# Reordering the five instruction streams of a software-pipelined transformer block with FP4 rounding

**Profiler page.** How to read it: one execution, slowest core, us unless ns; L and a number is a source line. 1 busy time by engine, 2 the same in 40 slices (tenths; PEclk the granted TensorE clock), 3 DMA queues, 4 the chain that set the end, 5 groups by cost and what they waited for, 6 DMA issues and landing times.

```text
span 478.1 us, 7279 instructions
## 1 busy us (share of the span) xinstructions
PE 436.8 (91%) x2449; PEld 263.9 (55%) x2449; DVE 390.3 (82%) x1137; ACT 305.5 (64%) x694; POOL 310.7 (65%) x381
## 2 busy tenths in 40 slices
PE   3887999999999999999999999999999999986555
PEld 2453545656566574756565655647575656453424
DVE  3565379797998989897979899898989798987674
ACT  1374757686767868686867677686768676653322
POOL 5613466868768586877686785858776867464622
PEclk9898899999999999999999999999999999999797
DMA  4000000000101010101001010101010000000000
GB/s 111 22 1 23 0 24 0 25 21 1 45 2 45 0 45 1 45 1 43 3 1 45 0 47 0 45 0 46 0 46 1 15 10 0 23 1 22 1 22 22
DMA packets 18886, 9.65 MB, mean 20 GB/s; under 512 B 1121, under 2 KB 18850, under 8 KB 18850
## 3 DMA queue, kind: packets, MB, share of 16 engines
q1 hardware_dynamic: 18850, 9.20, 6.8%
HBM read 5.00 MB, written 4.19 MB: 19 GB/s over the span
## 4 chain that ended last, share of the span: by engine, by line
PE 73%; ACT 13%; DVE 8%; POOL 4%; issue 1%; SPq 1%; DMA 0%; ACTq 0%
PE ps_b L863 12%; PE ps_score L851 11%; PE ps_probsT L857 10%; PE ps_gate L880 6%; PE ps_up L894 5%; ACT probsT L387 5%; PE ps_up L884 4%; PE ps_gate L870 3%; ACT probs L382 3%; PE ps_b L894 3%; PE ps_up L843 3%; PE ps_gate L836 3%; PE ps_gate L894 3%; PE ps_up L889 2%; DVE neg_max L568 2%; DVE hid L619 2%
## 5 line engine op out<-in xcount | busy, mean ns | idle before, releaser
L382 ACT ACTIVATE probs<-ps_score,neg_max 128x512 f32<-128x512 f32 x128 | 87.6, 687 | 33.6 <-DVE neg_max L568 31.8
L568 DVE TENSOR_REDUCE neg_max<-ps_score 128x1 f32<-128x512 f32 x128 | 85.8, 684 | 24.7 <-PE ps_score L851 22.9
L857 PEld LDWEIGHTS ps_probsT<-ident,probs 128*128 128x128 f32 x512 | 58.6, 143 | 55.7 <-ACT probsT L387 23.1
L857 PE MATMUL ps_probsT<-ident,probs 128*128 128x128 f32 x512 | 79.6, 284 | 6.8 <-ACT probs L382 4.2
L293 POOL TENSOR_TENSOR hid_v<-hid_v,hid_shrunk 128x352 f32<-128x352 f32 x64 | 53.8, 851 | 41.5 <-DVE hid_v L637 41.5
L851 PE MATMUL ps_score<-kT,qT 64*128 64x512 f32 x256 | 74.5, 659 | 1.5 <-ACT probs L382 1.3
L387 ACT ACTIVATE probsT<-ps_probsT 128x512 f32<-128x512 f32 x128 | 72.9, 599 | 1.2 <-PE ps_probsT L857 1.0
L289 POOL TENSOR_TENSOR hid_v<-hid,hid_inv 128x352 f32<-128x352 f32 x64 | 53.5, 847 | 19.8 <-DVE hid_inv L630 19.8
L863 PE MATMUL ps_b<-probsT,v 128*64 128x512 f32 x256 | 58.5, 598 | 1.3 <-ACT probsT L387 0.7
L880 PE MATMUL ps_gate<-gateT,uT 128*128 128x352 f32 x128 | 50.6, 476 | 5.2 <-DVE gated L615 4.4
L401 ACT ACTIVATE tanh_g<-ps_gate 128x352 f32<-128x352 f32 x64 | 29.6, 462 | 38.1 <-PE ps_gate L880 38.1
(11 more groups left out here) (105 smaller groups left out, 838.3 us busy)
## 6 DMA issues: line engine op xcount, KB each, us to landing
x_in<-in_x SPq DMA_DIRECT2D x16, 256.0 KB, 3.1
out_x<-y SPq DMA_DIRECT2D x16, 256.0 KB, 2.4
fw<-in_w_down SPq DMA_DIRECT2D x1, 176.0 KB, 2.4
fw<-in_w_gate SPq DMA_DIRECT2D x2, 64.0 KB, 2.2
fw<-in_w_up SPq DMA_DIRECT2D x2, 64.0 KB, 2.1
w_raw<-in_wq_w SPq DMA_DIRECT2D x1, 64.0 KB
w_raw<-in_wk_w SPq DMA_DIRECT2D x1, 64.0 KB
w_raw<-in_wv_w SPq DMA_DIRECT2D x1, 64.0 KB
```

The lines of the kernel that those rows point to most:

```text
L382: act.activation(probs[s][:, :], ps_score[s % H][:, :], ACT.Exp, bias=neg_max[:, s:s + 1], accum_out=row_sum[b % 2][:, s:s + 1]).then_inc( ...
L568: dve.tensor_reduce(neg_max[:, s:s + 1], ps_score[s % H][:, :], AX.X, ALU.max, negate=True).then_inc(max_done[s], 1)
L857: ins = pe.transpose(ps_pT[s][:, k * P:(k + 1) * P], probs[s][:, k * P:(k + 1) * P], ident[:, :])
```

**Timings so far.**

| | before |
|---|---|
| time, median of 3 runs | 479.18 us (477.26 to 479.96) |
| the profiled execution's own time | 480.01 us |
| its span in the profile | 478.1 us |
| PE (TensorE) busy | 436.8 us, 91% |
| DVE (VectorE) busy | 390.3 us, 82% |
| ACT (ScalarE) busy | 305.5 us, 64% |
| POOL (GpSimd) busy | 310.7 us, 65% |
| DMA | 9.65 MB, 20 GB/s on average |
| chain that ended last | PE 73%, ACT 13%, DVE 8%, POOL 4% |

**Reference program.**

```python
x = x + attention(layernorm(x))           # 16 x 512 x 128, f32, 2 heads of 64
x = x + ffn(layernorm(x))

def attention(x):
    q, k, v = (x @ w.T + b for each of q, k, v)
    A = softmax(q k^T / 8)                  # 512 x 512 for each head
    return (A v) @ wo.T + bo

def fp4(x):                                 # blocks of 16 along the last dim
    scale = max(max(abs(x)) / 6, 1e-12)     # one for each block
    return nearest of (0, .5, 1, 1.5, 2, 3, 4, 6) to abs(x)/scale, * sign(x) * scale

def ffn(x):                                 # 128 -> 352 -> 128
    h = silu(fp4(x) @ fp4(w_gate).T) * (fp4(x) @ fp4(w_up).T)
    return fp4(h) @ fp4(w_down).T
```

**Modification.** The order of the calls in `step` is another on all five engines, and some stages move to another step number. On PE the output projection of sequence n-2 stands directly behind the first score pair of sequence n-1, the transposed hidden tile 1 goes ahead of that pair, and the first transposed probabilities follow in the same step. The last hidden tile's transposes go behind them, and the down products of tiles 0, 3 and 2 follow one another. On DVE the two rounding passes of `u` (`u_round`, `u_unround`) stand behind the first residual, where they stood ahead of the first row maximum. ACT and POOL follow the new order; the stores of the output are issued one step later, behind the load. Several stages have another PSUM bank. The number and the sizes of the matmuls, vector operations and copies stay the same.

The diff, cut: the banks, the end of DVE's step, the whole of PE's step.

```diff
-        ps_xT, ps_q, ps_k, ps_v = ps_a, ps_gate, ps_a, ps_up
-        ps_pT = (ps_probsT[1], ps_probsT[0], ps_probsT[1], ps_probsT[1], ps_probsT[0], ps_probsT[1], ps_probsT[0], ps_probsT[1])
-        ps_attn, ps_proj, ps_uT = ps_b, (ps_gate, ps_a), ps_b
-        ps_hT = (ps_up, ps_b, ps_gate, ps_up)
+        ps_s = (ps_score, ps_score, ps_score, ps_score)
+        ps_xT, ps_q, ps_k, ps_v = ps_a, ps_b, ps_a, ps_up
+        ps_pT = (ps_probsT[1], ps_probsT[1], ps_probsT[0], ps_probsT[1], ps_probsT[0], ps_probsT[1], ps_probsT[0], ps_probsT[1])
+        ps_attn, ps_proj, ps_uT = ps_gate, (ps_b, ps_a), ps_gate
+        ps_g = (ps_gate, ps_gate, ps_gate, ps_gate)
+        ps_u = (ps_up, ps_up, ps_up, ps_up)
+        ps_hT = (ps_gate, ps_up, ps_b, ps_up)
 ...
                 if has(4):
                     wait(dve, down_psum[1], n - 3)
-                    if n in (17, 18, 19):
-                        wait(dve, y_stored[(n - 6) % 2], stores(n - 6))
+                    wait(dve, y_stored[(n - 6) % 2], stores(n - 6))
                     residual_out(n - 4, 1)
+                if has(3):
+                    wait(dve, u_r_done, n - 2)
+                    u_round(n - 3)
+                    wait(dve, u_sum_done, n - 2)
+                    u_unround(n - 3)
+                if has(1):
+                    wait(dve, score_psum[0], n)
+                    row_max(n - 1, 1)
+                if has(4):
                     wait(dve, down_psum[0], n - 3)
                     residual_out(n - 4, 0)
-                if has(1):
-                    wait(dve, score_psum[0], n)
-                    row_max(n - 1, 1)
+                    wait(dve, down_psum[3], n - 3)
+                    residual_out(n - 4, 3)
+                if has(2):
+                    wait(dve, half_done, n - 1)
+                    add_head1(n - 2)
                 if has(4):
                     wait(dve, down_psum[2], n - 3)
                     residual_out(n - 4, 2)
-                if n == 1:
-                    round_ffn_weights(2)
-                if has(4):
-                    wait(dve, down_psum[3], n - 3)
-                    residual_out(n - 4, 3)
-                if has(2):
-                    wait(dve, half_done, n - 1)
-                    add_head1(n - 2)
-                if has(3):
-                    wait(dve, tanh_done[0], n - 2)
-                    gate_times_tanh(n - 3, 0)
-
-            steps(step, oldest=4)
+
 ...
             def step(n, has):
                 if has(5):
+                    wait(pe, hid_fp4_done[2], n - 4)
+                    transpose_hidden(n - 5, 2)
                     wait(pe, hidT_done[0], n - 4)
                     down_product(n - 5, 0)
-                    wait(pe, hid_fp4_done[2], n - 4)
-                    if n - 3 < B:
-                        wait(pe, half_done, n - 2)
-                    transpose_hidden(n - 5, 2)
-                if has(4):
-                    wait(pe, y_done[1], n - 4)
-                    if n == 4:
-                        wait(pe, u_fp4_done, n - 3)
-                    transpose_u(n - 4)
-                if has(5):
-                    wait(pe, hid_fp4_done[3], n - 4)
-                    wait(pe, y_done[0], n - 4)
-                    transpose_hidden(n - 5, 3)
+                    wait(pe, hidT_done[3], n - 4)
+                    down_product(n - 5, 3)
                     wait(pe, hidT_done[2], n - 4)
                     down_product(n - 5, 2)
-                    wait(pe, hidT_done[3], n - 4)
-                    down_product(n - 5, 3)
-                if has(4):
-                    wait(pe, uT_done, n - 3)
-                    wait(pe, y_done[2], n - 4)
-                    if n == 4:
-                        wait(pe, half_done, n - 2)
-                    gate_product(n - 4, 0)
-                if has(2):
-                    wait(pe, probs_done[0], n - 1)
-                    transpose_probs(n - 2, 0)
+                if has(4):
+                    wait(pe, u_fp4_done, n - 3)
+                    wait(pe, y_done[0], n - 4)
+                    transpose_u(n - 4)
+                if has(2):
                     wait(pe, probs_done[1], n - 1)
                     scores(n - 2, 1)
                 if has(4):
+                    wait(pe, uT_done, n - 3)
+                    gate_product(n - 4, 0)
+                if has(2):
+                    wait(pe, probsT_done[0], n - 1)
+                    transpose_probs(n - 2, 1)
+                if has(4):
+                    wait(pe, y_done[3], n - 4)
+                    if n == 4:
+                        wait(pe, uT_done, n - 3)
+                    up_product(n - 4, 0)
+                if has(1):
+                    wait(pe, x_norm_done, n)
+                    wait(pe, x_mid_done, n - 2)
+                    transpose_norm(n - 1)
+                if has(2):
+                    wait(pe, probs_done[2], n - 1)
+                    transpose_probs(n - 2, 2)
+                if has(4):
                     wait(pe, gated_done[0], n - 3)
                     gate_product(n - 4, 1)
                 if has(2):
-                    wait(pe, probs_done[1], n - 1)
-                    transpose_probs(n - 2, 1)
-                if has(4):
-                    wait(pe, uT_done, n - 3)
-                    up_product(n - 4, 0)
-                if has(1):
-                    wait(pe, x_norm_done, n)
-                    if n == 3:
-                        wait(pe, x_mid_done, n - 2)
-                    transpose_norm(n - 1)
-                if has(2):
-                    wait(pe, probs_done[2], n - 1)
-                    transpose_probs(n - 2, 2)
+                    wait(pe, probs_done[3], n - 1)
+                    scores(n - 2, 2)
+                if has(4):
+                    wait(pe, hid_done[0], n - 3)
+                    up_product(n - 4, 1)
+                if has(2):
+                    wait(pe, probsT_done[1], n - 1)
+                    transpose_probs(n - 2, 3)
                 if has(4):
                     wait(pe, gated_done[1], n - 3)
                     gate_product(n - 4, 2)
-                if has(2):
-                    wait(pe, probs_done[3], n - 1)
-                    scores(n - 2, 2)
-                if has(4):
-                    wait(pe, hid_done[0], n - 3)
-                    up_product(n - 4, 1)
-                if has(1):
-                    wait(pe, x_normT_done, n)
-                    project_k(n - 1)
-                if has(4):
-                    wait(pe, gated_done[2], n - 3)
-                    gate_product(n - 4, 3)
-                    wait(pe, hid_done[1], n - 3)
-                    up_product(n - 4, 2)
                 if has(2):
                     wait(pe, probs_done[4], n - 1)
                     transpose_probs(n - 2, 4)
                     wait(pe, probs_done[5], n - 1)
                     scores(n - 2, 3)
-                    wait(pe, probsT_done[2], n - 1)
-                    transpose_probs(n - 2, 3)
+                    wait(pe, probsT_done[3], n - 1)
+                    transpose_probs(n - 2, 5)
+                if has(4):
+                    wait(pe, hid_done[1], n - 3)
+                    up_product(n - 4, 2)
+                    wait(pe, gated_done[2], n - 3)
+                    gate_product(n - 4, 3)
+                if has(1):
+                    wait(pe, x_normT_done, n)
+                    project_k(n - 1)
                 if has(4):
                     wait(pe, hid_done[2], n - 3)
                     up_product(n - 4, 3)
-                if has(2):
-                    wait(pe, probsT_done[3], n - 1)
-                    transpose_probs(n - 2, 5)
-                if has(1):
-                    wait(pe, gated_done[3], n - 3)
-                    if n in (1, 2, 3):
-                        wait(pe, x_normT_done, n)
+                if has(1):
+                    wait(pe, x_normT_done, n)
                     project_q(n - 1)
                 if has(2):
                     wait(pe, probs_done[6], n - 1)
                     transpose_probs(n - 2, 6)
-                    wait(pe, probsT_done[5], n - 1)
+                    wait(pe, probs_done[7], n - 1)
                     transpose_probs(n - 2, 7)
                 if has(1):
                     wait(pe, hid_done[3], n - 3)
@@ -1004,25 +985,36 @@
                     transpose_ffn_weights()
                 if has(2):
                     wait(pe, probsT_done[7], n - 1)
+                    if n == 17:
+                        wait(pe, gated_done[3], n - 3)
                     attend_values(n - 2)
-                if has(1):
-                    wait(pe, q_done, n)
+                if has(4):
+                    wait(pe, hid_fp4_done[1], n - 3)
+                    if n - 1 < B:
+                        wait(pe, v_done, n)
+                    transpose_hidden(n - 4, 1)
+                if has(1):
+                    wait(pe, k_done, n)
+                    if n in (1, 3):
```

(229 more changed lines are left out.)

114 lines of the change are left out of this document (29 added, 85 removed).

**Estimate beforehand.** The prediction took PE's order and length of work as the bound: 0.2 plus 0.2 won, 0.1 lost, about 0.3 us less in some 15 steps, 4.5 us, fill and drain unchanged, giving 474.7 us, between 467 and 482.

**Outcome.** The kernel needs nearly the same time, 0.46% more.

| | before | after |
|---|---|---|
| median of 20 runs each | 478.03 us (476.52 to 480.12) | 479.96 us (478.96 to 481.63) |
| ratio | | 1.0046, 95% interval 1.0032 to 1.0060 |
| the profiled execution's own time, its span | 480.01, 478.1 us | 478.98, 477.0 us |
| one step in the steady part | 26.12 us | 26.24 us |

The change made the kernel slower by 0.46%. The steps are read from the starts of the product with the values: twelve equal intervals in each of the two traces.

What follows compares the result with a forecast made beforehand.

Steps and rivals of the forecast that it cites:

- PE bounds the steady part: In the steady part PE, busy 317.66 of 320 us, sets the time; only what lies between its instructions can be won.
- The new neighbours: On PE: score pair beside projection saves about 0.2 us a step, fewer weight-load waits for copied probabilities another 0.2.
- Waits at short distances: New short distances, shortest at u's two roundings behind the first residual, cost PE about 0.1 us a step.
- The strongest way to the other side: u's chain late every step: 0.5 us lost in 15 steps less 0.4 won, 481 us; slower overall got 0.19.
- DVE falling behind: Added to u's late chain, DVE (busy 287.43 of 320 us) not keeping up would raise the time to 485 us.

**Why the prediction was wrong.**

The forecast was 474.7 us, from 0.3 us less in each of 15 steps; the kernel took 479.96 us against 478.03 before. That lies inside the stated range, 467 to 482, but the change went the other way.

The main cause of the measured outcome: the new order makes POOL's `x_norm` (the normalised input of the next sequence) late, by way of the output projection of the same step. On DVE the two roundings of `u` now stand behind `x_half`, which needs the projection, and behind the first residual, which needs the down product after it. POOL rescales `u` when they end, and behind that come `x_bias` (input plus output bias, 1.23 us) and `x_norm` (3.12 us) in its queue. PE, which by then is through all that stands ahead of it in its own queue, waits 0.70 us in every step for `x_norm`; in the kernel before `x_norm` was ready 0.80 us early. That wait ate all of PE's gain, and the step went from 26.12 to 26.24 us, twelve times: 1.4 of the 1.9 us between the medians. The other 0.5 us are not settled. They would lie in fill and drain, which in the two profiled executions went the other way by 2.5 us.

Point by point:

- *PE bounds the steady part, so only the time between its instructions can be won.* Nearly true of the kernel before, in which PE waited 0.26 us a step for a copy by ACT; no longer of the changed one, where the bound is a loop over PE, DVE and POOL. That it is closed is shown by one more pass of `x_bias`'s size on POOL: the step grew by 1.23 us, to 27.47, and the kernel took 496.15 us in a single run. That it is the cause is shown by taking `x_bias` out of it, behind `x_norm`, with a third input buffer so that the loads don't suffer: step 25.50 us, 470.80 us, ratio 0.985 to the kernel before.
- *The new neighbours save PE 0.4 us a step.* The mechanism was right and the size too small: 26.12 less 25.50 is 0.62. From the starts in the traces: the score pair, the projection and the transposes of two hidden tiles took 2.95 us and now take 2.76 (0.19; predicted 0.2). The up product behind which PE waited for copied probabilities went from 0.85 to 0.59 (0.26; predicted 0.2); the waits of PE's weight loads for such copies fell from 18.4 us in 26 waits to 9.9 in 13. The four down products went from 2.95 to 2.78 (0.17, not predicted). The Trainium skill, page "TensorEngine Tiling (Array Packing)", section "Key Properties", says that a change of the tiling mode drains TensorE; the 0.19 us saved with one such change fewer agrees with it in kind, but no run tried that change alone.
- *Waits at short distances cost 0.1 us a step.* This is the step that failed: the wait was 0.70 us, not 0.1. The right chain was named, u's two roundings behind the first residual, and followed to the wrong reader. PE's transposes of `u`, which the forecast watched, did not wait at all: it put them 3.5 us behind the start of the first down product, PE came to them after 4.29, and `u` was ready after 3.91. The loss came two instructions later in POOL's queue: the forecast went as far as the rescaling, and said nothing of what else POOL had to issue behind it and when PE wanted that.
- *The strongest way to the other side was u's chain late in every step, 481 us.* It came out nearly so, 479.96 us, with `x_norm` in the place of `u`. That the number is so near is partly luck: 0.5 us lost and 0.4 won were assumed, and both turned out larger, 0.70 and 0.62, so that their difference stayed at about 0.1.
- *DVE falling behind* was no part of it: the kernel with 470.80 us keeps DVE busier (297.65 of 320 us) than the changed one (290.73).

Three other ways out of the loop didn't work, each for a reason that its trace shows. With the roundings of `u` put back ahead of the first row maximum, the wait moved to the first transposed probabilities (step 26.45 us, 489.20 us). With `x_bias` in POOL's idle time ahead of the rescaling, it ran against DVE's second rounding, which went from 0.69 to 1.65 us (step 26.19 us, 481.36 us). And `x_bias` behind `x_norm` without the third input buffer held up the next load, and DVE with it (507.23 us).

**What to carry to other kernels.**

When in-order engines are reordered, follow every moved instruction to its consumer and then on through the rest of that consumer's queue: what stands behind it is delayed as well. Look for a closed loop from a stage back to itself one step later; a reorder that shortens the busiest engine's work gives nothing if such a loop is as long as the old step, as here (26.24 us against 26.12). Before an instruction is moved out of a loop, ask what its end releases: here a buffer, and with it the next load (507.23 us without a third buffer, 470.80 with it).

**What the runs showed of the hardware that was not expected.**

An add on POOL and a rounding on DVE held each other up when they ran side by side. A rounding with two inputs in SBUF took 0.69 us on DVE alone and 1.65 us beside an add on POOL, which itself went from 1.27 to 1.78 us; the rounding ended 0.56 us after the add did. The rounding ahead of it, which began 0.03 us before the add, took 0.68 us and was not held up: of two that met, the one that had begun first went through. The Trainium skill, page "SBUF — State Buffer", section "Who interferes with whom", says that a DVE instruction with two SBUF inputs and a GpSimd instruction that reads SBUF contend, and that the later one is blocked rather than slowed; the trace agrees to about 0.1 us. Had the add begun only at the end of the first rounding, and the second rounding only at the end of the add, they would have ended 0.14 and 0.13 us later than they did (278.51 and 279.06 against 278.37 and 278.93 us).

The start of the program varies, and the granted clock goes along with it. Of the eight profiles, three show 0.79 of full speed between 18 and 26 us and reach the first product with the values at 36.1 to 36.3 us; five show 1.00 and reach it at 34.0 to 34.9. The clock in this stretch is not the whole of it: in the three, PE came to the first transposed probabilities at 20.1 to 20.3 us, in the others at 18.7 to 19.6, after projections that ran slower at a granted clock shown as 1.00. Two of the three have the same order of work on PE as the changed kernel, which is one of the five, so the order alone does not explain it; no run settles what does. The spread is as large as the whole measured difference, so one pair of profiles could not have told the sign of this change.
